# Head projection of an attention block once per pair of batches in three fp32r terms, and the probability turns in one run

## What was changed

The head projection runs once per pair, in slots of odd c, behind the first two jobs: per feature block three fp32r products with 256 columns (Wo_hi by headT_hi, Wo_hi by headT_lo, Wo_lo by headT_hi), with Wo stationary, so that y comes out transposed in O0. VectorE copies it to yT, TensorE turns it into T1, and VectorE adds it to X for both batches. The heads are copied from PSUM as a high part (O0 by ScalarE, O1 by VectorE) and a low part (both by VectorE). The four turn groups of the probabilities run one behind the other into the banks T0, T1, O1, T0. Orders on ScalarE and VectorE are changed to go with it, and Wo is split once into a high and a low part. Waits that name counts of the new semaphores replace the old ones.

```diff
+        headT_hi = sb("headT_hi", [P, FEATS, 2 * P], F32R)
+        headT_lo = sb("headT_lo", [P, FEATS, 2 * P], F32R)
+        yT = sb("yT", [P, 2 * P])
         rowmin = sb("rowmin", [P, 2, HEADS])
...
+        PT = (T0, T1, O1, T0)
...
                 if c >= 1:
                     act.wait_ge(heads_done, 2 * (4 * i + c))
-                act.activation(probT[:, 4 * g:4 * g + 4, :], T0[:, :].rearrange("p (h j) -> p h j", h=4),
+                act.activation(probT[:, 4 * g:4 * g + 4, :], PT[g][:, :].rearrange("p (h j) -> p h j", h=4),
                                ACT.Copy).then_inc(probT_act, 1)
 
             def job(i, c, n):
@@ -351,15 +359,32 @@
                 if kind == "qk":
...
+            def head_hi_copy(i, c):
+                act.wait_ge(heads_done, 2 * (4 * i + c) + 1)
+                act.activation(headT_hi[:, 0:4, c % 2 * P:c % 2 * P + P],
+                               O0[:, :].rearrange("p (j t) -> p j t", j=4), ACT.Copy)\
+                    .then_inc(head_hi0, 1)
+
             def slot(i, c, filler=None):
                 jobs = pair_there(i, c, 1)
                 if there(i, c - 1):
                     exps(i, c - 1, 3)
+                if there(i, c - 2):
+                    head_hi_copy(i, c - 2)
+                if there(i, c - 1):
                     probT_copy(i, c - 1, 0)
                 first = isinstance(i, int) and 4 * i + c == 0
                 if there(i, c):
...
+                if there(i, c - 1):
+                    probT_copy(i, c - 1, 2)
                 if there(i, c):
                     exps(i, c, 1)
-                if there(i, c - 1):
-                    probT_copy(i, c - 1, 2)
...
-            def headT_copy(i, c, o):
-                dve.wait_ge(heads_done, 2 * (4 * i + c) + o + 1)
-                if c >= 1:
-                    dve.wait_ge(y_done, 4 * i + c)
-                dve.tensor_copy(headT[:, 512 * o:512 * o + 512], O[o][:, :]).then_inc(headT_done, 1)
-
-            def add_y(i, c):
-                dve.wait_ge(y_done, 4 * i + c + 1)
-                dve.wait_ge(resid_done, 2 * i + c // 2 + 1)
-                xb = X[:, bass.ds((4 * i + c) * P, P)]
-                dve.tensor_tensor(xb, O0[:, 0:P], xb, ALU.add).then_inc(x_done, 1)
+            def head_hi_copy(i, c):
+                dve.wait_ge(heads_done, 2 * (4 * i + c) + 2)
+                dve.tensor_copy(headT_hi[:, 4:8, c % 2 * P:c % 2 * P + P],
+                                O1[:, :].rearrange("p (j t) -> p j t", j=4)).then_inc(head_hi1, 1)
+
+            def head_lo_copy(i, c, o):
+                dve.wait_ge((head_hi0, head_hi1)[o], 4 * i + c + 1)
+                cut = (slice(None), slice(4 * o, 4 * o + 4), slice(c % 2 * P, c % 2 * P + P))
+                dve.tensor_tensor(headT_lo[cut], O[o][:, :].rearrange("p (j t) -> p j t", j=4),
+                                  headT_hi[cut].bitcast(F32), ALU.subtract)\
+                    .then_inc((head_lo0, head_lo1)[o], 1)
+
+            def yT_copy(i, p):
+                dve.wait_ge(yT_done, 2 * i + p + 1)
+                dve.tensor_copy(yT[:, :], O0[:, 0:2 * P]).then_inc(yT_out, 1)
+
+            def add_y(i, p):
+                dve.wait_ge(y_done, 2 * i + p + 1)
+                dve.wait_ge(resid_done, 2 * i + p + 1)
+                xp = X[:, bass.ds((4 * i + 2 * p) * P, 2 * P)]
+                dve.tensor_tensor(xp, T1[:, 0:2 * P], xp, ALU.add).then_inc(x_done, 2)
...
             def slot(i, c, filler=None):
                 jobs = pair_there(i, c, 1)
                 first = isinstance(i, int) and 4 * i + c == 0
+                odd, pair = c % 2 == 1, c // 2 - 1
                 if there(i, c - 2):
-                    headT_copy(i, c - 2, 0)
-                    headT_copy(i, c - 2, 1)
+                    head_hi_copy(i, c - 2)
+                    head_lo_copy(i, c - 2, 1)
                 if there(i, c):
                     mask_max(i, c, 0)
                     if first:
                         pair_norm(0, 1)
-                    mask_max(i, c, 1)
                 if there(i, c - 1):
                     inverse(i, c - 1, 3)
-                if there(i, c - 1):
+                if there(i, c):
+                    mask_max(i, c, 1)
+                if there(i, c - 2):
+                    head_lo_copy(i, c - 2, 0)
+                if there(i, c - 1) and not jobs:
                     probT_copy(i, c - 1, 1)
                 if there(i, c):
                     mask_max(i, c, 2)
                     if first:
                         first_v_copy(1)
                         turn_lo(0, 1, TURN_1)
+                if there(i, c - 1) and not jobs:
+                    probT_copy(i, c - 1, 3)
+                if there(i, c):
                     mask_max(i, c, 3)
+                if there(i, c - 1) and jobs:
+                    probT_copy(i, c - 1, 1)
                 if there(i, c + 1):
                     batch_bias(i, c + 1)
                 if first:
                     first_v_copy(3)
                 if there(i, c):
                     inverse(i, c, 0)
-                if c % 2 == 1 and pair_there(i, c, 2):
+                if odd and pair_there(i, c, 2):
                     pair_norm(i, c // 2 + 2)
-                if there(i, c - 2) and jobs:
-                    add_y(i, c - 2)
-                if there(i, c - 1):
+                if there(i, c - 1) and jobs:
                     probT_copy(i, c - 1, 3)
-                if there(i, c - 2) and not jobs:
-                    add_y(i, c - 2)
+                if there(i, c - 2) and odd:
+                    yT_copy(i, pair)
                 if jobs:
                     job(i, c, 2)
                 if there(i, c):
                     inverse(i, c, 1)
                 if filler:
                     filler()
-                if c % 2 == 0 and pair_there(i, c, 2):
+                if not odd and pair_there(i, c, 2):
                     pair_stats(i, c // 2 + 2)
                 if there(i, c) and not first:
                     inverse(i, c, 2)
@@ -579,7 +623,9 @@
                     job(i, c, 5)
                 if first:
                     inverse(i, c, 2)
-                if c % 2 == 1 and pair_there(i, c, 2):
+                if there(i, c - 2) and odd:
+                    add_y(i, pair)
+                if odd and pair_there(i, c, 2):
                     turn_lo(i, c // 2 + 2, A2)
...
+                dve.tensor_scalar(Wo_hi[:, :, :], Wo_sb[:, :, :], gates[:, 0:1], None, ALU.mult)\
                     .then_inc(wo_ready, 1)
+                dve.wait_ge(wo_ready, 1)
+                dve.scalar_tensor_tensor(out=Wo_lo[:, :, :], in0=Wo_sb[:, :, :], scalar=gates[:, 0:1],
+                                         in1=Wo_hi[:, :, :].bitcast(F32), op0=ALU.mult,
+                                         op1=ALU.subtract).then_inc(wo_ready, 1)
...
             def turn_probs(i, c, g):
                 b = 4 * i + c
+                first = isinstance(i, int) and b == 0
                 pe.wait_ge(prob_done, 4 * b + g + 1)
-                if not (isinstance(i, int) and b == 0) or g >= 2:
-                    pe.wait_ge((probT_act, probT_dve)[g % 2], 2 * b + g // 2)
+                if g == 0 and not first:
+                    pe.wait_ge(probT_dve, 2 * b)
+                if g == 1 and c % 2 == 1 and not (isinstance(i, int) and b == 1):
+                    pe.wait_ge(x_done, AHEAD + b - 1)
+                if g == 2 and not first:
+                    pe.wait_ge(head_lo1, b)
+                if g == 3:
+                    pe.wait_ge(probT_act, 2 * b + 1)
                 for n in range(4):
-                    t = pe.transpose(T[g % 2][:, n * P:n * P + P], prob[:, c % 2, 4 * g + n, :],
+                    t = pe.transpose(PT[g][:, n * P:n * P + P], prob[:, c % 2, 4 * g + n, :],
                                      ident[:, :])
                 t.then_inc(turned_done, 1)
 
@@ -863,8 +921,10 @@
                 par, r = c // 2 % 2, c % 2
                 pe.wait_ge(v_out, 4 * (2 * i + c // 2) + 2 * r + 2)
                 if not (isinstance(i, int) and b == 0):
-                    pe.wait_ge(headT_done, 2 * b)
-                    pe.wait_ge(x_done, b)
+                    pe.wait_ge(head_lo0, b)
+                    pe.wait_ge(head_lo1, b)
+                if not (isinstance(i, int) and b < 2) and c >= 2:
+                    pe.wait_ge(yT_out, 2 * i + c // 2)
                 pe.wait_ge(probT_act, 2 * b + 2)
                 pe.wait_ge(probT_dve, 2 * b + 2)
...
-            def project(i, c, part=range(FEATS)):
-                b = 4 * i + c
-                pe.wait_ge(headT_done, 2 * b + 2)
-                if isinstance(i, int) and b == 0:
-                    pe.wait_ge(wo_ready, 1)
-                for j in part:
-                    m = pe.matmul(O0[:, 0:P], headT[:, j * P:j * P + P], Wo_sb[:, j, :],
-                                  start=(j == 0), stop=(j == FEATS - 1))
-                if FEATS - 1 in part:
-                    m.then_inc(y_done, 1)
```

(108 more changed lines are left out.)

## The program it belongs to

```python
def xattn(q, k, v, Wq, Wk, Wv, Wo, bo, mask):
    qh, kh, vh = split_heads(q @ Wq), split_heads(k @ Wk), split_heads(v @ Wv)
    dots = einsum('bhid,bhjd->bhij', qh, kh) * DIM_HEAD ** -0.5
    dots = where(mask, -max, dots); dots = where(causal, -max, dots)
    attn = softmax(dots, axis=-1)
    out = einsum('bhij,bhjd->bhid', attn, vh)
    return merge_heads(out) @ Wo + bo

x = x + tanh(g_xattn[0]) * xattn(layernorm(x), ctx, ctx, Wq, Wk, Wv, Wo, bo, mask)
x = x + tanh(g_ffn[0]) * ffn(layernorm(x), ...)   # fake-quantised weights plus LoRA, GELU between
```

## The kernel as it stood

| | |
|---|---|
| median of three executions | 460.27 us (460.04 to 461.73) |
| the profiled execution | 460.56 us, span 458.8 us |
| granted TensorE clock | 1.00 of full speed |
| TensorE busy | 448.1 us (98%) |
| TensorE weight loads busy | 413.7 us (90%) |
| VectorE busy | 348.4 us (76%) |
| ScalarE busy | 335.6 us (73%) |
| GpSimd busy | 179.6 us (39%) |
| head projection matmuls | 512 passes, 62.9 us busy |

### One profiled run, no edit

One profiled execution on the slowest core, in us unless ns is written; L12 is line 12 of the kernel. 1 busy time (PEld: TensorE's weight loads), 2 busy tenths in 40 slices (PEclk: granted clock), 3 DMA queues, 4 the chain that ended last, 5 costly groups with the idle time before them and its releaser, 6 DMA issues.

```text
span 458.8 us, 13744 instructions
## 1 busy us (share of the span) xinstructions
PE 448.1 (98%) x4519; PEld 413.7 (90%) x4519; DVE 348.4 (76%) x1682; ACT 335.6 (73%) x1281; POOL 179.6 (39%) x189
## 2 busy tenths in 40 slices
PE   7989999999999999999999999999999998899997
PEld 7779999999999999999989999889999998799897
DVE  4988878787887878787888898877879879545541
ACT  4798777777777777777888777677777778655531
POOL 3364434444334444343434334343435445423420
PEclk9999999999999999999999999999999999999999
DMA  6730000000000000000000000000000000001012
GB/s 205 227 94 14 2 14 2 11 0 11 0 11 0 11 0 11 0 11 0 12 2 13 2 2 14 1 14 1 1 2 2 2 1 3 1 1 46 27 44 69
DMA packets 14987, 10.21 MB, mean 22 GB/s; under 512 B 2176, under 2 KB 13072, under 8 KB 14944
## 3 DMA queue, kind: packets, MB, share of 16 engines
q1 hardware_dynamic: 13712, 8.48, 6.5%
q10 hardware_dynamic: 1232, 1.18, 0.8%
HBM read 7.56 MB, written 2.10 MB: 21 GB/s over the span
## 4 chain that ended last, share of the span: by engine, by line
PE 90%; DVE 4%; ACT 3%; DMA 1%; issue 1%; ACTq 0%; DVEq 0%
PE A L845 13%; PE O L875 12%; PE T L857 12%; PE O L887 12%; PE A L783 10%; PE A L784 10%; PE A L785 10%; PE T L1059 6%; ACT prob L337 2%; DMA prob<-in_L_xattn_Wq 1%; PE A L792 1%; DVE v L474 1%; ACT probT L346 1%; PE O L1029 1%; DVE prob L499 0%
## 5 line engine op out<-in xcount | busy, mean ns | idle before, releaser
L243 POOL TENSOR_TENSOR prob<-prob,invsum 128x512 f32<-128x512 f32 x128 | 133.6, 1048 | 222.7 <-DVE invsum L507 222.7
L337 ACT ACTIVATE prob<-prob,rowmin 128x128 f32<-128x128 f32 x512 | 198.0, 393 | 2.2 <-DVE rowmin L499 2.2
L499 DVE CUSTOM_DVE_ANT_0 prob<-A,bias 128x128 f32<-128x128 f32 x512 | 113.0, 286 | 15.9 <-PE A L845 14.7
L337 ACT ACTIVATION_READ_ACCUMULATOR prob<-prob,rowmin 128x1 f32 x512 | 98.6, 193 | 0.0
L346 ACT ACTIVATE probT<-T 128x512 f32<-128x512 f32 x64 | 37.7, 589 | 79.3 <-PE T L857 79.3
L857 PE MATMUL T<-ident,prob 128*128 128x128 f32 x512 | 68.7, 277 | 0.2 <-POOL prob L243 0.2
L845 PE MATMUL A<-qk 64*128 64x128 f32 x1024 | 66.0, 278 | 2.0 <-DVE v L474 2.0
L845 PEld LDWEIGHTS A<-qk 64*128 64x128 f32 x1024 | 59.8, 188 | 7.8 <-issue 6.3
L331 ACT ACTIVATE qk<-A 128x512 f32<-128x512 f32 x120 | 64.9, 586 | 2.6 <-PE A L785 1.9
L875 PE MATMUL O<-probT,v 128*64 128x128 f32 x1024 | 63.1, 276 | 2.6 <-ACT probT L346 2.1
L875 PEld LDWEIGHTS O<-probT,v 128*64 128x64 f32 x1024 | 55.3, 137 | 11.0 <-issue 10.9
(11 more groups left out here) (174 smaller groups left out, 739.5 us busy)
## 6 DMA issues: line engine op xcount, KB each, us to landing
C<-in_ctx SPq DMA_DIRECT2D x16, 128.0 KB, 2.1
out<-X SPq DMA_DIRECT2D x7, 256.0 KB, 2.3
Wo_sb<-in_L_xattn_Wo SPq DMA_DIRECT2D x1, 512.0 KB, 11.2
maskb<-in_mask_BxS_bf SPq DMA_DIRECT2D x1, 448.0 KB, 14.0
prob<-in_L_xattn_Wk SPq DMA_DIRECT2D x1, 256.0 KB, 3.5
prob<-in_L_xattn_Wk ACTq DMA_DIRECT2D x1, 256.0 KB, 4.1
prob<-in_L_xattn_Wq SPq DMA_DIRECT2D x1, 256.0 KB, 5.7
prob<-in_L_xattn_Wq ACTq DMA_DIRECT2D x1, 256.0 KB, 6.6
```

The lines of the kernel that those rows point to most:

```text
L243: pool.tensor_tensor(pr, pr, invsum[:, c % 2, 4 * g:4 * g + 4].unsqueeze(2) .to_broadcast([P, 4, P]), ALU.mult).then_inc(prob_done, 1)
L337: e = act.activation(prob[:, c % 2, h, :], prob[:, c % 2, h, :], ACT.Exp, bias=rowmin[:, c % 2, h:h + 1], scale=-1.0, accum_out=rowsum[:, ...
L499: m = dve.tensor_tensor_reduce(prob[:, c % 2, h, :], A[g][:, n * P:n * P + P], bias[:, c % 2, :], 1.0, FMAX, ALU.add, ALU.min, rowmin[:, c ...
```

## Expected

The prediction took TensorE to bound the kernel: 460.3 us, less 9 of saved work, plus 16 of waits at turn group 3 and 1 for ScalarE, gives 468 us, range 455 to 475.

## Timing with the edit

The kernel now needs 2.5% more time.

| | before | changed |
|---|---|---|
| median, us | 460.4 (4 executions, 460.04 to 461.73) | 472.38 (4 executions, 471.66 to 473.78) |
| ratio | | 1.0252, 95% interval 1.0231 to 1.0273 |
| the profiled execution, us | 460.56, span 458.8 | 471.76, span 469.9 |

The change makes the kernel 2.5% slower. The profiled execution of the changed kernel shows a granted clock of 0.83 from 390 to 400 us (0.50 from 391 to 394 us) and 1.00 around it, a mean of 0.996. That does not explain the slowdown: the executions with a mean of 1.0 took 473.0 and 471.66 us, those with 0.996 took 471.76 and 473.78.

A forecast was written before the change was run, and what follows sets the result against it.

The forecast's parts named there:

- TensorE bounds the kernel, without a gap: Where the change acts, TensorE was taken as busy for 98% of the span, running each one-batch slot without a gap.
- The saved work: On TensorE, two projections (3.6 us) give way to 24 matmuls (2.8) and two turns (0.2): 0.6 us a pair, about 9 less.
- The chain at the start of the slot: Turn group 3 waits for VectorE's inverse and GpSimd's normalisation, ready at 3.8 us against 3.3: 16 to 18 us in 32 slots.
- ScalarE frees the job banks: In slots without projection, with a copy added (about 0.6 us a slot), ScalarE empties job banks just in time: at most 2 us more.
- The sum, 468 us: Whole kernel: 460.3 - 9 + 16 + 1 = 468 us; slower by over 0.5% given 0.68.
- The way to the other side: At turn group 3 the normalisation is ready in time, only saved work counts: about 452 us; faster by over 0.5% given 0.23.

## Afterwards

### Why the prediction was right, and where it was wrong

The main cause of the slowdown, 460.4 to 472.38 us: TensorE's own work fell, but the long projection that used to stand in every slot between the turns had covered two waits, and with it gone from there they lie open: the last group of probability turns (group 3) waits for GpSimd's normalisation in every slot, and in the slots without projection (even ones) the fifth job (job 4) waits for ScalarE to empty its bank. With turn group 3 moved behind two jobs and ScalarE's job copies moved ahead of a group of exponentials, the same instructions took 462.55 us. So these two waits, put right by order alone, are 9.8 of the 12 us, although part of the second came back as a wait of 0.52 us at the next scores. The other 2 us lie behind the slots, where the last pair's projection stands whole ahead of the feed-forward part; that is read from the traces, and no run tests it.

- **TensorE bounds the kernel, without a gap.** Right for the kernel before: the chain of work that ended last ran over it for 90% of the span.
- **The saved work, 0.6 us a pair, 9 in all.** Right. The three fp32r products of a pair took 2.83 us and the turns of y 0.22, against twice 1.79, so 0.53 a pair (0.64 where the products took 2.72), 8.5 to 10 us over 16 pairs. An fp32 product of 128 columns shows as two passes 0.11 us apart, 1.75 ns a column; an fp32r pass of 256 columns takes 0.115 us, 0.45 ns a column, about a quarter. The Trainium skill, page "FP8 and Floating Point Precision", section "TensorE Precision Notes", says that true fp32 takes four passes over high and low parts; the trace shows two passes for such a product and agrees in the time for a column. Three products instead of four then save a quarter, and here the turns of y take back 0.22 us of that.
- **The chain at the start of the slot: VectorE's copy and low part, masking, inverse, GpSimd's normalisation, then turn group 3.** The mechanism was right: with the inverse moved ahead of the low part, group 3 followed group 2 after 0.49 us instead of 0.79, and the kernel took 468.2 us. The size was too large. Expected were 0.5 us in each of 32 slots, 16 to 18 in all; measured are 0.33 (0.79 to 0.81 us between groups 2 and 3, where 0.47 is the distance without a wait) in slots 3 to 17 and mostly 0.1 to 0.3 in the later ones, and 1.7 in slot 1, the second one. Over the changed kernel's trace that is 10.7 us, 10.3 of them in the first 30 slots. The excess is arithmetic: the steps named, 0.1, 0.68, 0.7, 1.1, 1.04 and 0.1, add up to 3.72 us and not 3.8, and scores and three groups take 1.99 and 1.40 by the line of eight turns (0.93 us), 3.39 and not 3.3. Added up so, the prediction's own rows give a wait of 0.33 us, which is what was measured: group 3 started 3.71 us into the slot.
- **ScalarE frees the job banks "just as they are wanted: 2 us more at most".** This step failed, and the sum took only 1 us for it. Without the wait job 4 would come 7.0 us into an even slot, and ScalarE, which cannot start before turn group 0 is done and then has eight exponentials and two copies ahead of it, empties the bank only at about 7.4. Job 4's first pass comes 0.47 us late and the next one 0.1 more: some 0.57 us in each of the even slots 4 to 16. In the later ones, which also do feed-forward work between the jobs, it is 0 to 0.57; added up, 6.3 us, not 1 or 2. With the job copies early even slots fell from 10.94 to 10.55 us; with turn group 3 moved alone they stayed at 10.94, as the wait at job 4 grew from 0.31 to 0.73 us. The prediction priced what ScalarE gains in the slot (a copy of 0.6 us) and did not ask when, in its order, the one copy comes that TensorE waits for.
- **The end.** It was left out. From the last slots to the end the changed kernel needs 2.1 us more, and 1.9 to 2.0 more in every order tried.
- **The sum, 468 us.** Its size held in part by luck, as terms that were too large and too small offset each other. By the traces the first 30 slots have 8.4 us less work (14 pairs), 10.3 us of waits at group 3 and 6.3 at job 4, a sum of 8.2 of the 9.4 us that they took longer; behind them come 2.1 us, and the first scores started 0.4 us earlier. So the term for group 3 was some 6 us too large, that for ScalarE 5 too small, and the 2 us of the end were missing. 1.2 of the 11.1 us of span stay open.
- **The way to the other side, 452 us, with the normalisation ready in time.** Not what happened: even with it ready in time the kernel took 468.2 us, as ScalarE's copy stood next.

The count for the pair shown, whose projection took 2.72 us: 23.94 - 0.64 + 2 x 0.33 + 0.57 = 24.53, measured 24.65. A tenth of a microsecond a pair stays open, and so does why the projection's passes are 0.113 us apart in some pairs (in the middle of the run every other one) and 0.118 in the rest.

### What to carry to other kernels

A long operation in a full engine's order may be the cover for another engine's chain. Before it is shortened or moved, list for each instruction behind it when its inputs are ready, by the timeline of the old order; what is ready later than the new start is the price. When work is gathered into every second slot, look at the slot that became short: its other engines have the same work in less time, and their order counts there, not their busy share. And remove waits in pairs: moving group 3 alone gained 4.7 us, ScalarE's job copies alone 3.0, both 9.8.

### What the runs showed of the hardware

A stalled TensorE pays a little again when it starts: after the wait at job 4 the second pass came 0.22 us behind the first, where 0.11 to 0.12 is usual. The same is seen where a job in fp32r follows fp32 turns (213.44, then 213.65 in the changed kernel), so a change from fp32 to fp32r passes costs about 0.1 us and so does a restart.

A lower clock cost almost nothing here, as the work behind it would have waited. In the profiled execution of the changed kernel TensorE waited 1.78 us for a copy, until 390.63, and then ran at a granted clock of 0.50 (1.2 GHz) from 391 to 394 us: the 32 passes of that attention took 3.52 us, 1.97 in the four kernels with another order, at full clock behind a wait of the same length or longer. It was 1.55 us late at the next scores. But in the slot that these scores begin, group 3 followed group 2 after 0.64 us, where the others waited for GpSimd's normalisation and took 1.95 to 1.96, and from the last scores but one batch to the end it needed 85.3 us, the others 85.1 to 85.2.
